# Second attention: block transposes on VectorE and DMA exchange in place of TensorE transposes

### What is the reference?

```python
b, s, e = inputs.shape                                   # 4, 512, 128
QKV = inputs @ Wqkv_w.T + Wqkv_b
...
scores = jnp.einsum('bhqd,bhkd->bhqk', Q, K) / math.sqrt(HEAD_DIM)
scores = scores + mask[None, None]                       # causal
m = jnp.max(scores, axis=-1, keepdims=True)
z = jnp.exp(scores - m)
S = z / (jnp.sum(z, axis=-1, keepdims=True) + ghost.reshape(1, -1, 1, 1))
A = jnp.einsum('bhqk,bhkd->bhqd', S, V)
A = A.transpose(0, 2, 1, 3).reshape(b, s, NHEAD * HEAD_DIM)
return A @ Wo_w.T + Wo_b
```

### What was edited?

The probabilities stay undivided and in one buffer. VectorE transposes each query tile's probabilities in blocks of 32 x 32, which leaves the blocks on the wrong partitions; 16 DMAs a pair, one for each pair of 32-partition quadrants, move them to the right ones. The value product reads the result with its query columns in four groups. The reciprocals are widened by GpSimd to a tile of 128 x 512, turned by TensorE (four transposes a pair), copied to SBUF by ScalarE, and GpSimd multiplies the output of the pair by them in place. `SQ` is 32, `QUADS` 4, `SLOTS` 13 and `RUN` 832 elements.

```diff
+    def p_rows(i):
+        return flat[:, 0:2 * CAUSAL].rearrange("p (a n) -> p a n", a=2)[:, :, ROW_AT[i]:ROW_AT[i + 1]]
+
+    def squares(n):
+
+        at = 2 * CAUSAL + (n % 2) * QUADS * RUN
+        return flat[:, at:at + QUADS * RUN].rearrange("p (g r) -> p g r", g=QUADS)
+
+    def turned(n):
+
+        at = 2 * CAUSAL + (2 + n % 2) * QUADS * RUN
+        return flat[:, at:at + QUADS * RUN].rearrange("p (g r) -> p g r", g=QUADS)
+
+    def blocks_in(n):
+        return c.odd_in if n % 2 else c.even_in
+
+    def out_at(n):
+
+        b, p = divmod(n, PAIRS)
+        at = 2 * CAUSAL + 4 * QUADS * RUN
+        v_flat = c.v_a[:].rearrange("p b t h d -> p (b t h d)")
+        return (c.out_more[:, 3, :] if b % 2 else flat[:, at:at + S], c.out_more[:, 0, :], c.out_more[:, 1, :], c.out_more[:, 2, :],
+                c.o_sb[:], c.a_chan[:], v_flat[:, 7 * S:8 * S], c.pre[:, 0, :])[p]
+
+    inv_chan = c.pre[:, 1, :]
...
-            def turn_b(n, a, u):
-
-                if u == 0:
-                    pe.wait_ge(c.p_normal, TILES * (n + 1))
-                if a == 0 and u < 2:
-                    step_before = n + 1
-                    b, p = divmod(step_before, PAIRS)
-                    wait(pe, c.xp_dve, 4 * (n - 1) + 3 + u)
-                    if p in VALUE_STEPS and step_before < ALL:
-                        pe.wait_ge(c.vb_ok, values_before(step_before) + u + 1)
-                    if p == OUT_STEP and b > 0 and step_before < ALL:
-                        pe.wait_ge(c.b_added, TILES * (b - 1) + 3 + u)
-                elif (a, u) in ((0, 2), (1, 2)):
-                    pe.wait_ge(c.xp_act, 2 * n + a + 1)
-                else:
-                    pe.wait_ge(c.xp_dve, 4 * n + 1 + u)
-                col = 0
-                for kt in UNITS[u]:
-                    for qt in range(kt, TILES):
-                        at = ROW_AT[qt] + kt * P
-                        mm = pe.transpose(ps[:, unit_bank(a, u), col:col + P], p_at(n, a)[:, at:at + P], c.ident[:])
-                        col += P
-                mm.then_inc(c.xp_ps, 1)
-
-            def times_values_b(n, kt):
-
-                if kt == 0:
-                    pe.wait_ge(c.vb_ok, values_for(n))
-                    pe.wait_ge(c.gated_ok, 3)
-                    wait(pe, c.ob_sb, n)
-                    pe.wait_ge(c.xp_act, 2 * n + 2)
-                    pe.wait_ge(c.xp_dve, 4 * n + 4)
-                w = (TILES - kt) * P
-                for a in range(2):
-                    h = (2 * n + a) % HEADS
-                    mm = pe.matmul(ps[HD_B * a:HD_B * (a + 1), 6, kt * P:S], c.v_b[:, kt, h * HD_B:(h + 1) * HD_B],
-                                   pt_at(n, a)[:, COL_AT[kt]:COL_AT[kt] + w],
-                                   start=(kt == 0), stop=(kt == TILES - 1))
-                if kt == TILES - 1:
-                    mm.then_inc(c.ob_ps, 1)
+            def turn_reciprocals(n):
+
+                step_before = n + 3
+                b, p = divmod(step_before, PAIRS)
+                pe.wait_ge(c.wide_ok, n + 1)
+                wait(pe, c.r_sb, n)
+                if p in VALUE_STEPS + (VALUE_STEPS[-1] + 1,) and step_before < ALL:
+                    pe.wait_ge(c.vb_ok, values_before(step_before))
+                if p == OUT_STEP + 1 and b > 0 and step_before < ALL:
+                    pe.wait_ge(c.b_added, TILES * b)
+                for t in range(TILES):
+                    mm = pe.transpose(ps[:, 4, t * P:(t + 1) * P], c.a_tok[:, t, :], c.ident[:])
+                mm.then_inc(c.r_turned, 1)
+
+            def times_values_b(n):
+
+                pe.wait_ge(c.vb_ok, values_for(n))
+                pe.wait_ge(c.gated_ok, 3)
+                wait(pe, c.ob_sb, n)
+                pe.wait_ge(blocks_in(n), BLOCKS_IN * (n // 2 + 1))
+                for kt in range(TILES):
+                    for a in range(2):
+                        h = (2 * n + a) % HEADS
+                        first = (a * SLOTS + 4 * kt) * SQ
+                        rows = slice(HD_B * a, HD_B * (a + 1))
+                        out = ps[rows, 6, :].rearrange("p (g n) -> p g n", g=QUADS)[:, :, kt * SQ:P]
+                        mm = pe.matmul(out, c.v_b[:, kt, h * HD_B:(h + 1) * HD_B],
+                                       turned(n)[:, :, first:first + P - kt * SQ],
+                                       start=(kt == 0), stop=(kt == TILES - 1))
+                mm.then_inc(c.ob_ps, 1)
...
-            def copy_turned(n, a, u):
-                col, w = unit_columns(u)
-                dve.wait_ge(c.xp_ps, 6 * n + 3 * a + u + 1)
-                wait(dve, c.ob_ps, n - 1)
-                dve.tensor_copy(pt_at(n, a)[:, col:col + w], ps[:, unit_bank(a, u), 0:w]).then_inc(c.xp_dve, 1)
+            def turn_squares(n, i):
+
+                dve.wait_ge(c.s_exp, UNITS_OF_PAIR * n + 2 * i + 2)
+                if i == 0:
+                    wait(dve, blocks_in(n), BLOCKS_IN * (n // 2))
+                for a in range(2):
+                    to = squares(n).rearrange("p g (a s q) -> p a s g q", a=2, s=SLOTS)[:, a, bass.ds(i, i + 1, step=3), :, :]
+                    dve.transpose(to, p_rows(i)[:, a, :].rearrange("p (k g q) -> p k g q", g=QUADS, q=SQ))\
+                       .then_inc(c.squares_ok, 1)
...
+                if following:
+                    low(n + 1, 0, c.qb_hi, c.qb_lo)
+                if ahead:
+                    input_low_b(b + 1)
                 if n >= 1:
                     reciprocals(n - 1)
-                if following:
-                    low(n + 1, 0, c.qb_hi, c.qb_lo)
-                if n >= 2:
-                    copy_turned(n - 2, 0, 1)
-                if ahead:
-                    input_low_b(b + 1)
+                    turn_squares(n - 1, 3)
 
                 maxima_b(n, 1)
...
-            def copy_turned(n, a):
-                act.wait_ge(c.xp_ps, 6 * n + 3 * a + 1)
-                wait(act, c.ob_ps, n - 1)
-                act.activation(pt_at(n, a)[:, 0:S], ps[:, unit_bank(a, 0), :], ACT.Copy).then_inc(c.xp_act, 1)
+            def keep_reciprocals(n):
+                act.wait_ge(c.r_turned, n + 1)
+                wait(act, c.o_normal, n)
+                act.activation(inv_chan, ps[:, 4, :], ACT.Copy).then_inc(c.r_sb, 1)
 
             def keep_output_b(n):
                 act.wait_ge(c.ob_ps, n + 1)
-                if n % PAIRS == 0:
+                if n % PAIRS == 1:
                     wait(act, c.wob_ps, TILES * (n // PAIRS))
-                act.activation(out_at(n % PAIRS), ps[:, 6, :], ACT.Copy).then_inc(c.ob_sb, 1)
+                act.activation(out_at(n).rearrange("p (t g q) -> p t g q", t=TILES, g=QUADS),
+                               ps[:, 6, :].rearrange("p (g t q) -> p t g q", g=QUADS, t=TILES), ACT.Copy)\
+                   .then_inc(c.ob_sb, 1)
...
+            for n in range(ALL):
+                sp.wait_ge(c.squares_ok, UNITS_OF_PAIR * (n + 1))
+                wait(sp, c.ob_ps, n - 1)
+                for g in range(QUADS):
+                    for h in range(QUADS):
+                        sp.dma_start(turned(n)[SQ * h:SQ * (h + 1), g, :], squares(n)[SQ * g:SQ * (g + 1), h, :])\
+                          .then_inc(blocks_in(n), 16)
...
-            def normalise(n):
+            def widen_reciprocals(n):
 
                 pool.wait_ge(c.inv_ok, n + 1)
-                for i in range(TILES):
-                    w = (i + 1) * P
-                    pool.tensor_tensor(p_rows(n, i), p_rows(n, i), c.inv_b[:, :, i:i + 1].broadcast_to([P, 2, w]),
-                                       ALU.mult).then_inc(c.p_normal, 1)
+                wait(pool, c.r_turned, n)
+                pool.tensor_tensor(c.a_tok[:].rearrange("p t (a d) -> p t a d", a=2),
+                                   c.inv_b[:, n % 4, :, :].rearrange("p a (t d) -> p t a d", d=1)
+                                   .broadcast_to([P, TILES, 2, HD_B]),
+                                   c.zero[:].rearrange("p (a b d) -> p a b d", a=1, b=1)
+                                   .broadcast_to([P, TILES, 2, HD_B]), ALU.add).then_inc(c.wide_ok, 1)
+
+            def divide_output(n):
+
+                pool.wait_ge(c.ob_sb, n + 1)
+                pool.wait_ge(c.r_sb, n + 1)
+                pool.tensor_tensor(out_at(n), out_at(n), inv_chan, ALU.mult).then_inc(c.o_normal, 1)
```

More of the change, by code:

```diff
@@ L51 @@
 ROW_AT = [P * i * (i + 1) // 2 for i in range(TILES + 1)]
-COL_AT = [sum((TILES - k) * P for k in range(n)) for n in range(TILES + 1)]
-UNITS = [(0,), (1,), (2, 3)]
+SQ = 32
+QUADS = P // SQ
+SLOTS = 13
+RUN = 2 * SLOTS * SQ
+BLOCKS_IN = 16 * QUADS * QUADS
 def nth(b, per, n):
@@ L142, in memory @@
     c.den_b = c.sb("den_b", [P, 2, TILES])
-    c.inv_b = c.sb("inv_b", [P, 2, TILES])
+    c.inv_b = c.sb("inv_b", [P, 4, 2, TILES])
+    c.out_more = c.sb("out_more", [P, 4, S])
 def semaphores(c):
@@ L168, in semaphores @@
         "vb_ps", "vb_ok", "qb_ps", "qb_hi", "qb_lo", "kb_ps")
[L169 to L172, removed]
```

(110 more changed lines are left out.)

19 lines of the change are left out of this document (removed).

### What does the profiler show before the change?

One profiled execution on the slowest core, in us unless ns is written; L12 is line 12 of the kernel. 1 busy time (PEld: TensorE's weight loads), 2 busy tenths in 40 slices (PEclk: granted clock), 3 DMA queues, 4 the chain that ended last, 5 costly groups with the idle time before them and its releaser, 6 DMA issues. The chain is left out here.

```text
span 681.9 us, 11884 instructions
## 1 busy us (share of the span) xinstructions
PE 622.8 (91%) x4032; PEld 356.9 (52%) x4032; DVE 502.5 (74%) x1355; ACT 420.8 (62%) x1033; POOL 307.5 (45%) x308
## 2 busy tenths in 40 slices
PE   3899999999998987689999999999999999999794
PEld 2434344344343434455556676565765565765573
DVE  4778898898889558587778758877668787577644
ACT  2148878878977665357666646766557666466321
POOL 5664784563444225153544433635235625244400
PEclk9559999999999799699999999999999999999997
DMA  8000000000000000000000000000000000000011
GB/s 269 17 1 1 1 0 2 1 1 1 1 1 2 1 0 1 0 1 1 1 2 1 1 2 1 1 0 1 1 1 2 1 1 2 1 1 1 0 32 32
DMA packets 8204, 6.68 MB, mean 10 GB/s; under 512 B 1232, under 2 KB 7632, under 8 KB 8016
## 3 DMA queue, kind: packets, MB, share of 16 engines
q1 hardware_dynamic: 7568, 5.85, 2.7%
q10 hardware_dynamic: 576, 0.07, 0.1%
HBM read 4.87 MB, written 1.05 MB: 9 GB/s over the span
## 5 line engine op out<-in xcount | busy, mean ns | idle before, releaser
L1627 POOL TENSOR_TENSOR probs<-probs,inv_b 128x256 f32<-128x256 f32 (+3 forms) x128 | 157.7, 1263 | 187.5 <-DVE inv_b L1163 187.5
L1428 ACT ACTIVATE probs<-ps,neg_max_b 128x128 f32<-128x128 f32 (+3 forms) x256 | 132.5, 524 | 134.4 <-DVE neg_max_b L1144 134.3
L1063 DVE TENSOR_REDUCE neg_max<-ps 128x1 f32<-128x512 f32 x256 | 162.7, 683 | 25.7 <-PE ps L674 22.7
L1364 ACT ACTIVATE probs<-ps 128x512 f32<-128x512 f32 x256 | 141.7, 615 | 36.3 <-PE ps L681 36.0
L1144 DVE CUSTOM_DVE_ANT_0 ps<-ps,causal_mask 128x128 f32<-128x128 f32 (+3 forms) x256 | 120.5, 512 | 22.1 <-PE ps L796 22.0
L821 PE MATMUL ps<-ident,probs 128*128 128x128 f32 x640 | 96.6, 281 | 2.6 <-ACT probs L1435 1.6
L821 PEld LDWEIGHTS ps<-ident,probs 128*128 128x128 f32 x640 | 69.8, 141 | 50.5 <-ACT probs L1435 25.7
L796 PE MATMUL ps<-stack 64*128 64x128 f32 (+3 forms) x768 | 94.2, 351 | 0.0
L836 PE MATMUL ps<-probs,v_b 128*64 128x256 f32 (+3 forms) x512 | 89.6, 453 | 2.9 <-DVE probs L1152 1.5
L674 PE MATMUL ps<-stack,q_stack 32*128 32x512 f32 x256 | 78.8, 534 | 9.6 <-DVE neg_max L1063 7.6
L1131 DVE SCALAR_TENSOR_TENSOR stack<-ps,bqkb,stack 128x512 fp32r<-128x512 f32 x64 | 47.9, 748 | 47.4 <-ACT stack L1415 47.4
(11 more groups left out here) (138 smaller groups left out, 897.7 us busy)
## 6 DMA issues: line engine op xcount, KB each, us to landing
v_b<-in_wb SPq DMA_DIRECT2D x1, 1536.0 KB, 8.3
x_res<-in_x SPq DMA_DIRECT2D x4, 256.0 KB, 4.8
out<-x_res SPq DMA_DIRECT2D x4, 256.0 KB, 2.6
bvb<-in_bvb SPq DMA_DIRECT2D x1, 512.0 KB, 5.8
wob<-in_wob SPq DMA_DIRECT2D x1, 512.0 KB, 7.1
probs<-in_wka SPq DMA_DIRECT2D x1, 256.0 KB, 3.4
probs<-in_wqa SPq DMA_DIRECT2D x1, 256.0 KB, 3.7
ident<-in_ident ACTq DMA_DIRECT2D x1, 64.0 KB, 2.9
```

The costliest lines, as they stand in the source:

```text
L1063: dve.tensor_reduce(c.neg_max[:, s % 2, j + a, qt:qt + 1], ps[:, n_bank(("N", s, i, a)), :], AX_X, ALU.max, negate=True).then_inc(c.n_free, 1)
L1364: act.activation(probs(j + a, kt), ps[:, t_bank(("T", n, a)), :], ACT.Exp, scale=SCALE_A)\
L1428: act.activation(p_at(n, a)[:, ROW_AT[i]:ROW_AT[i] + w], ps[:, 2 * (i % 2) + a, 0:w], ACT.Exp, scale=-1.0, bias=c.neg_max_b[:, h, i:i + 1] ...
L1627: pool.tensor_tensor(p_rows(n, i), p_rows(n, i), c.inv_b[:, :, i:i + 1].broadcast_to([P, 2, w]), ALU.mult).then_inc(c.p_normal, 1)
```

### How fast was the old version?

| | |
|---|---|
| profiled execution, its time | 683.65 us |
| its span | 681.9 us |
| TensorE busy | 622.8 us (91%) |
| VectorE busy | 502.5 us (74%) |
| ScalarE busy | 420.8 us (62%) |
| GpSimd busy | 307.5 us (45%) |
| mean granted TensorE clock | 0.956 |

### What happened to the run time?

New time over old: 1.049, so slower.

The changed kernel takes 717.24 us, median of 4 runs (715.25 to 717.95), against 683.08 us: a ratio of 1.049, 95% interval 1.046 to 1.0525, or 34.2 us more. The profiled execution took 717.7 us with a span of 715.9 us. The forecast of 691 us had the side right and its range holds the time, but the loss is over four times the 8 us that it gave.

What follows compares the result with a forecast made beforehand. TensorE bounded the kernel before at 11.43 us a pair; VectorE would be next: 9.8 us work plus 1.5 and 0.3 us waits, 11.6 us. About +5 us over 32 pairs and +3 in the tail gave 691 us, range 662 to 730.

Steps and rivals of the forecast that it cites:

- the 8 us that it gave: Whole kernel: about +5 us from +0.2 us on 32 pairs, and +3 us in the tail.
- TensorE is relieved of 2.4 us a pair: TensorE, second attention: probability transposes save 3.0 us a pair, reciprocals add 0.6; it would need about 9.0 us.
- VectorE's work rises from 8.3 to 9.8 us: VectorE, each pair: four copies go (2.2 us), eight block transposes come (3.7 us), making 9.8 us of work.
- VectorE's wait for ScalarE's high part, 1.5 us a pair, stays: VectorE, each pair: this 1.5 us wait is no wait for TensorE and stays, making 11.3 us with the work.
- Of the waits for TensorE, 1.6 us a pair, about 0.3 us are left: VectorE, each pair: about 0.3 us of waits for output and value products are left.
- the 11.6 us of the forecast: Steady pair after the change: 9.8 us VectorE work, 1.5 us wait for ScalarE, about 0.3 us other waits.
- The same 0.2 us on all 32 pairs: All 32 pairs: each grows by 0.2 us, about +5 us in the kernel.
- The exchange hides, little waiting: 16 DMAs a pair, issued 0.47 us apart, 7.6 us, some 10 with landing; buffer wanted later, so little waiting.
- The tail costs 3 us: Tail: the last pair's exchange has less to hide behind, +3 us.

### Why the prediction had the side right and the size wrong

**The main cause.** The change moves work from TensorE to VectorE, and the waits of VectorE for TensorE, which were to make room for it, did not go away. From the first step's start to the last one's, VectorE worked 302.4 us instead of 265.0, 37.4 us more. Its waits for TensorE fell only from 50.2 to 36.3 us, 13.9 us; those for ScalarE rose by 3.9 us, from 45.2, and those for the exchange came to 3.9 us. That makes 31.3 us, and the stretch grew by 31.4. That VectorE's work is on the path was tried from both sides. With some 1.25 us of block transposes a pair added to VectorE in the kernel before, TensorE untouched, it worked 32.5 us more and the kernel took 699.4 us, 15 us more than before. With VectorE's transposes in the changed kernel cut to their first 32 columns, it worked 72.1 us less and the kernel took 683.1 us, 34 us less. In both, a microsecond of VectorE's work was worth somewhat under half a microsecond. By that rate the 37.4 us account for about 17 of the 34 us, an estimate from these two runs.

**The second part.** By that estimate the other half comes with what else the change does, and TensorE's lower clock is part of it. In three steps of each batch and in several of the first batch, the granted clock falls to 0.70 to 0.85 on average (1.00 in the kernel before, from 320 to 640 us); the value product then takes 4.07 instead of 2.38 us, and VectorE waits behind it for the next scores. With 16 transposes, whose result nothing reads, added to TensorE in the steps without a value projection, five steps that had been at the low clock and now got the full one went from 72.4 to 62.2 us together, where the kernel before has 58.7. The kernel as a whole went only from 717.2 to 713.8 us, since the added work was in the way in other steps, so the 10 us are shown in these steps and not as a saving of the kernel. The two parts overlap and are not to be added up: in the steps at the low clock, the cut transposes saved little (16.72 us became 16.83, 13.58 became 12.62).

Point by point:

- *TensorE is relieved of 2.4 us a pair.* Right where the clock was full (11.09 to 8.63 us and 11.08 to 8.97 in two steps), and less in busy time over one batch, where part of its work ran at the low clock: 9.91 us a step against 11.36, 1.45 us less.
- *VectorE's work rises from 8.3 to 9.8 us.* Right within 0.3 us. It was 8.37 and became 9.59 us a step over one batch. The eight transposes take 3.55 us, where 3.7 had been taken from the mask pass over the same widths. A transpose of 128 columns lasts 289 ns and of 512 columns 664 ns, close to the mask pass (311 and 713 ns). The Trainium skill gives 311 ns for a 128x128 transpose on VectorE in bf16 ("VectorE: DVE Perf Modes", section "The three transpose paths"); for float32 this trace has 289 ns, close to it.
- *VectorE's wait for ScalarE's high part, 1.5 us a pair, stays.* Right: 11.7 us in eight steps, 11.8 before. ScalarE now starts that high part earlier, and VectorE's small reciprocal work no longer stands ahead of its own low part; that the two made up for each other was not tried.
- *Of the waits for TensorE, 1.6 us a pair, about 0.3 us are left.* This is the step that failed. The forecast let the waits fall by 1.3 us a pair; over the 31 steps they fell by 0.45 us, from 50.2 to 36.3 us in total, 1.2 us a step. VectorE's waits for TensorE in the eight steps of a batch (us in total, times, longest), in the kernel before:

```profile
DVE x_res L1179 <- PE ps L860: 5.9, 4, 1.5
DVE ps L1144 <- PE ps L796: 4.9, 14, 0.8
DVE v_b L1171 <- PE ps L324: 1.4, 4, 0.4
```

and in the kernel after:

```profile
DVE ps L1114 <- PE ps L804: 4.6, 6, 1.2
DVE x_res L1153 <- PE ps L859: 3.6, 3, 1.5
```

After the change 8.2 us of eight steps are still spent waiting for TensorE, 1.0 us a step instead of 0.3, and the waits are fewer and longer. 3.8 of the 4.6 us for scores lie in the three steps at the low clock. In two full-clock steps with a value projection there was no such wait, and they took 11.4 us, within the 11.6 us of the forecast. The forecast treated TensorE as out of the picture once its sum was below VectorE's, and reckoned with one clock for it. The waits for the output product fell, but hang on eight matmuls at a time, which the change did not touch. The 0.7 us a step that were missed here are what raised the growth of a step from the forecast 0.2 to the measured 0.85 us (6.8 us in eight steps); VectorE's work came out 0.2 us under the forecast, and 0.2 us more of waits for ScalarE and the exchange made up for that.
- *The same 0.2 us on all 32 pairs.* Wrong. The first eight steps alone took 14.0 us more (111.6 against 97.6): VectorE worked 10.3 us more, and its waits for TensorE did not fall at all, 12.8 us before and 13.8 after. The mixings of two batches are woven into them, and two of them ran at a mean clock of 0.70 (13.35 and 12.13 us before, 16.72 and 17.11 after).
- *The exchange hides, little waiting.* Right in the main: with the 16 DMAs a pair left out the kernel took 711.6 us, 5.6 us less, with intervals that overlap. They were issued 0.64 us apart and not 0.47, so 10 us a pair in steps of 10.2 to 15.2 us. VectorE waited 3.9 us for them in the 31 steps. With VectorE's transposes cut to 32 columns, its waits for the exchange came to 11.1 us in 160.
- *The tail costs 3 us.* It cost 3.5, and 2.6 of them went with the exchange when that was left out (65.6 us from the start of the last step on, against 63.0).

How the rest of the loss divides between the fallen clock and the new order of TensorE's list, where the value product now stands in one block ahead of the second scores, was not tried apart: no run kept the change and put the product back in pieces.

### What carries over to other kernels?

When work is moved off the busiest engine, don't take the next engine's waits for the relieved one as gone; ask of each wait whether it hangs on that engine's total or on a single result. VectorE was 73% busy in the steady part, and yet 1.2 us more work a step lengthened a batch of eight steps by 6.8 us, since its waits for TensorE fell from 1.6 to 1.0 us a step and not to 0.3. Ask also what the relieved engine does when it idles: here its clock fell, its remaining work stretched, and the waits for it came back as fewer, longer ones. And sum by step: the first eight of 32 steps took 14.0 of the 34 us. When a trial takes work away to find a cause, compare how much it takes with how much the change had added: here it was 72 us against 37.

### What did the runs show of the hardware?

- Over a batch of eight steps TensorE's clock was at full rate in four of the five with a value projection or an output product (busy 8.6 to 12.7 us of 11.4 to 15.2) and fell after a step with 6.52 us of 10.24; the fifth (12.35 of 12.85 us busy, clock 0.85) began while it was still low. Work that nobody reads brought it back (1.00 where it had been 0.70), a case where 2.4 us of matmuls added in the step ahead went with a step of 13.36 instead of 16.72 us. The clock of one stretch of the same instructions also differed between executions, 0.74 and 1.00 in the third step.
- SyncE issued small transfers between SBUF rows of 104 KB every 0.64 us (24 in 15.27 us), where single loads of 64 KB at the start came every 0.47 us; they landed 2.2 us after issue and moved some 140 GB/s.
- A block transpose in float32 cost VectorE about what the mask pass over the same columns did, 289 to 664 ns against 311 to 713 for 128 to 512 columns; writing its blocks to four places 3.3 KB apart did not make it longer: 664 ns for 512 columns, where the transposes added to the kernel before, with their result in one piece, took 700. The moving operand of the value product in four strided groups did not cost TensorE anything at the full clock: 2.38 us for its 16 matmuls, against 2.37 us for the same 16 standing in one block in the kernel before (at 638.0 us).
